# Reordering the head of a fused FFN kernel: where the adapter projections stand, when half of x is fetched, where the down adapter is split

### Which function is being tuned?

```
# layer 0, on x of 8 x 128 tokens, width 512; F = 1376, rank 16, 16 adapters
def lora_add(base, inp, A, B):
    Ab = A[layer_idx][lora_indices]; Bb = B[layer_idx][lora_indices]
    t = einsum('bri,bni->bnr', Ab, inp)
    return base + einsum('bor,bnr->bno', Bb, t) * SCALE
gate = lora_add(x @ W_gate.T, x, A_gate, B_gate)
up   = lora_add(x @ W_up.T,   x, A_up,   B_up)
act  = silu(gate) * up
down = lora_add(act @ W_down.T, act, A_down, B_down)
x = x + down @ dequant(int8 weights).T + bias
# layer 1: two routed low-rank layers on x, each base + top-2 gated adapters
x = x + L1_ffn(L1_cond(x))
```

### What was edited?

Five things move; what is computed stays the same.

- TensorE's order in the head was: chunk 0 half 0, projection of half 0, chunk 1 half 0, adapter products (0,0) and (1,0), projection of half 1, chunk 0 half 1. It becomes: chunk 0 half 0, chunk 1 half 0, both projections, first part of chunk 0 half 1, adapter product (0,0), second part, adapter products (1,0) and (0,1), chunk 1 half 1. Some PSUM banks are exchanged for that, and two waits on banks follow them.
- The ids are fetched after the first weights and the first tile of x; the second half of x waits for tile 3 of the first half instead of tile 1; the adapter matrices of chunk 1 are fetched ahead of the weights of chunk 2.
- The masked projection `TM` gets a second buffer; the lists of ScalarE and VectorE are put in the new order.
- The three ScalarE splits of the down adapter, all in chunk 6 before, stand one each in chunks 5, 6 and 7; VectorE's part stands behind `act_0` and `up_1` of chunk 7, no longer ahead of those of chunk 6.
- The router splits move from chunks 7 and 8 to 8 and 9, on VectorE behind `act_0` and `up_1`; the copy `SEL` moves from chunk 9 to 5.

```diff
--- before.py
+++ after.py
@@ -54,7 +54,7 @@
 SLOTS = 7
 T1, T2, T3, T4 = range(4)
 
-PLAIN_BANKS = {(0, 0): (4, 5), (1, 0): (6, 7), (0, 1): (0, 1), (1, 1): (4, 5), (2, 0): (0, 1), (2, 1): (6, 7)}
+PLAIN_BANKS = {(0, 0): (4, 5), (1, 0): (6, 7), (0, 1): (0, 1), (1, 1): (2, 3), (2, 0): (4, 5), (2, 1): (6, 7)}
 ITEMS = HALVES * FC
 LATE = 4
 TDB = (3, 4)
@@ -123,7 +123,7 @@
         wd_raw = ring("wd_raw", 186.5, 2, [P, D], F32, 2)
         ad_raw = at("ad_raw", 198.5, [P, B, FC, RANK])
         ADN = ring("ADN", 204, 4, [P, 2, HS * RANK], F32R, 0.5)
-        TM = at("TM", 206, [PAIR, 4, QT])
+        TM = ring("TM", 206, HALVES, [PAIR, 4, QT], F32, 8)
         TDM = at("TDM", 206, [P, TOK])
         bd_raw = at("bd_raw", 208, [HS * RANK, HALVES, D])
         TD1 = at("TD1", 208, [P, TOK], F32R)
@@ -224,9 +224,9 @@
             def load_x(k):
                 sp.dma_start(XF[:, k, half(0)], x[0, :, k, :]).then_inc(x_in[k], 16)
 
-            sp.dma_start(ids_sb[:, :], ids[0:1, :]).then_inc(ids_in, 16)
             load_w0(0)
             load_x(0)
+            sp.dma_start(ids_sb[:, :], ids[0:1, :]).then_inc(ids_in, 16)
             load_x(1)
             load_w0(1)
             load_x(2)
@@ -263,8 +263,8 @@
             load_a(0)
             load_a(1)
             load_b(0)
+            load_b(1)
             load_w(2)
-            load_b(1)
             for b in range(B):
                 sp.dma_start(ad_raw[:, b, :, :], a_dn[bass.DynSlice(who[b], 1)].rearrange("a p n -> p (a n)")).then_inc(ad_in, 16)
             load_b(2)
@@ -275,6 +275,8 @@
             load_wd(2)
             load_b(4)
             load_w(4)
+            sp.wait_ge(r_copy, 2)
+            sp.wait_ge(r_lo, 2)
             for b in range(B):
                 sp.dma_start(bd_raw[RANK * (b % HS):RANK * (b % HS) + RANK, b // HS, :],
                              b_dn[bass.DynSlice(who[b], 1)].rearrange("a r n -> r (a n)")).then_inc(bd_in, 16)
@@ -307,7 +309,7 @@
             nc.gpsimd.memset(f32(idle[:, :]), 0.0).then_inc(idle_zero, 1)
             nc.gpsimd.memset(warm[:, :], 0.0).then_inc(warm_zero, 1)
             nc.gpsimd.memset(f32(RT[:, :]), 0.0).then_inc(rt_zero, 1)
-            pool.wait_ge(x_in[1], 16)
+            pool.wait_ge(x_in[3], 16)
             pool.dma_start(cst[:, :], consts[:, :]).then_inc(cst_in, 16)
             for k in range(KD):
                 pool.dma_start(XF[:, k, half(1)], x[1, :, k, :]).then_inc(x_in[KD + k], 16)
@@ -354,8 +356,8 @@
 
             def rhs_gu(h):
                 act.wait_ge(t_masked, 4 * h + 4)
-                high(RGU[0:PAIR, h], TM[:, :, :]).then_inc(r_hi, 1)
-                high(RGU[2 * PAIR:3 * PAIR, h], TM[:, :, :]).then_inc(r_copy, 1)
+                high(RGU[0:PAIR, h], TM[h][:, :, :]).then_inc(r_hi, 1)
+                high(RGU[2 * PAIR:3 * PAIR, h], TM[h][:, :, :]).then_inc(r_copy, 1)
 
             def split_t(t):
                 act.wait_ge(tx_sum, t + 1)
@@ -369,7 +371,7 @@
                 nc.scalar.activation(sil[h][:, :], gate[:, :], ACT.Silu).then_inc(sil_done[h], 1)
 
             def seed(c):
-                act.wait_ge(sil_done[1], c) if c > PLAIN else act.wait_ge(act_done[0], PLAIN)
+                act.wait_ge(sil_done[1], c)
                 act.wait_ge(p1_done, c - PLAIN + 1)
                 high(Y[:, :], X[:, :]).then_inc(seeded, 1)
 
@@ -415,11 +417,11 @@
                 high(ADN[n % 4][:, 0, :].rearrange("p (b r) -> p b r", r=RANK), ad_raw[:, h * HS:(h + 1) * HS, f, :])
                 high(WDH[wd_slot(n)][:, :], wd_raw[n % 2][:, :]).then_inc(wd_hi, 1)
 
-            def split_bd():
+            def split_bd(j):
+                act.wait_ge(r_copy, 2)
+                act.wait_ge(r_lo, 2)
                 act.wait_ge(bd_in, 16 * B)
-                high(BD1[0:64, :, :], bd_raw[:, :, :])
-                high(BD1[64:128, :, :], bd_raw[:, :, :])
-                high(BD2[0:64, :, :], bd_raw[:, :, :]).then_inc(bd_hi, 1)
+                high((BD1[0:64], BD1[64:128], BD2[0:64])[j], bd_raw[:, :, :]).then_inc(bd_hi, 1)
 
             def split_rt(i):
                 act.wait_ge(rt_in, 16)
@@ -439,22 +441,24 @@
             split_x(2)
             split_x(3)
             split_w(1)
-            split_a(0)
             split_x(4)
             split_x(5)
+            split_a(0)
+            split_x(6)
+            split_x(7)
             split_a(1)
             split_b(0)
             rhs_gu(0)
             split_b(1)
-            split_x(6)
-            split_x(7)
+            rhs_gu(1)
             silu(0, 0)
             silu(1, 0)
-            rhs_gu(1)
-            for t in (T1, T2, T3, T4):
-                split_t(t)
+            split_t(T1)
             silu(0, 1)
             split_w(2)
+            split_t(T2)
+            split_t(T3)
+            split_t(T4)
             split_b(2)
             split_act0(0)
             split_wd(0)
@@ -494,10 +498,10 @@
                 else:
                     split_act1(FC + 1)
                     split_wd(FC + 1)
-                if c == 6:
-                    split_bd()
-                if c in (7, 8):
-                    split_rt(c - 7)
+                if c in (5, 6, 7):
+                    split_bd(c - 5)
+                if c in (8, 9):
+                    split_rt(c - 8)
             split_act0(FC - 1)
             silu(FC - 1, 1)
 
@@ -624,18 +628,16 @@
 
             def mask_t(h):
                 dve.wait_ge(t_done, h + 1)
-                if h:
-                    dve.wait_ge(r_copy, h)
                 for q in range(4):
                     p, r = q % 2, slice(q * PAIR, q * PAIR + PAIR)
-                    nc.vector.tensor_tensor(TM[:, q, :].rearrange("p (b n) -> p b n", b=2),
+                    nc.vector.tensor_tensor(TM[h][:, q, :].rearrange("p (b n) -> p b n", b=2),
                                             TGU[h][r, p * QT:(p + 1) * QT].rearrange("p (b n) -> p b n", b=2),
                                             pair_mask[r, 2 * p:2 * p + 2].unsqueeze(2).to_broadcast([PAIR, 2, P]), ALU.mult).then_inc(t_masked, 1)
 
             def rhs_gu(h):
                 dve.wait_ge(t_masked, 4 * h + 4)
                 dve.wait_ge(r_hi, h + 1)
-                rest(RGU[PAIR:2 * PAIR, h], TM[:, :, :], RGU[0:PAIR, h]).then_inc(r_lo, 1)
+                rest(RGU[PAIR:2 * PAIR, h], TM[h][:, :, :], RGU[0:PAIR, h]).then_inc(r_lo, 1)
 
             def sum_t(t):
                 k01, k23 = XF[:, 0:2], XF[:, 2:4]
@@ -706,32 +708,32 @@
             split_x(2)
             split_x(3)
             split_w(1)
-            split_a(0)
             split_x(4)
             split_x(5)
+            split_a(0)
+            split_x(6)
+            split_x(7)
             split_a(1)
-            split_b(0)
+            sum_t(T1)
             dve.wait_ge(cst_in, 16)
             mask_t(0)
+            split_b(0)
             rhs_gu(0)
+            mask_t(1)
             split_b(1)
-            split_x(6)
-            split_x(7)
+            rhs_gu(1)
             act_plain(0, 0)
             act_plain(1, 0)
-            sum_t(T1)
-            mask_t(1)
             sum_t(T2)
-            rhs_gu(1)
+            split_t(T1)
+            act_plain(0, 1)
+            split_w(2)
             sum_t(T3)
             sum_t(T4)
-            split_t(T1)
             split_t(T2)
-            act_plain(0, 1)
-            split_w(2)
             split_t(T3)
+            split_t(T4)
             split_b(2)
-            split_t(T4)
             split_act0(0)
             split_wd(0)
             act_plain(1, 1)
@@ -772,18 +774,18 @@
                 else:
                     split_act1(FC + 1)
                     split_wd(FC + 1)
-                if c == 6:
-                    dve.wait_ge(bd_hi, 1)
-                    rest(BD2[64:128, :, :], bd_raw[:, :, :], BD1[0:64, :, :]).then_inc(bd_lo, 1)
-                if c in (7, 8):
-                    dve.wait_ge(rt_hi, c - 6)
-                    for k in range(KD):
-                        last = rest(rt(c - 7, k, E, PAIR), rt_raw[:, c - 7, k, :], rt(c - 7, k, E))
-                    last.then_inc(rt_lo, 1)
-                if c == 9:
-                    nc.vector.tensor_copy(SEL[:, :], cst[:, C_SEL:C_SEL + P]).then_inc(sel_ready, 1)
                 act_0(c)
                 up_1(c)
+                if c == 5:
+                    nc.vector.tensor_copy(SEL[:, :], cst[:, C_SEL:C_SEL + P]).then_inc(sel_ready, 1)
+                if c == 7:
+                    dve.wait_ge(bd_hi, 3)
+                    rest(BD2[64:128, :, :], bd_raw[:, :, :], BD1[0:64, :, :]).then_inc(bd_lo, 1)
+                if c in (8, 9):
+                    dve.wait_ge(rt_hi, c - 7)
+                    for k in range(KD):
+                        last = rest(rt(c - 8, k, E, PAIR), rt_raw[:, c - 8, k, :], rt(c - 8, k, E))
+                    last.then_inc(rt_lo, 1)
 
             def down_rhs(h):
                 dve.wait_ge(tdn_done, (h + 1) * FC)
@@ -936,9 +938,9 @@
```

(21 more changed lines are left out.)

### What does the profiler show before the change?

How to read it: one execution, slowest core, us unless ns; L and a number is a source line. 1 busy time by engine, 2 the same in 40 slices (tenths; PEclk the granted TensorE clock), 3 DMA queues, 4 the chain that set the end, 5 groups by cost and what they waited for, 6 DMA issues and landing times.

```text
span 322.3 us, 4081 instructions
## 1 busy us (share of the span) xinstructions
PE 308.1 (96%) x1370; PEld 248.1 (77%) x1370; DVE 191.7 (59%) x379; ACT 147.2 (46%) x245; POOL 4.9 (2%) x13
## 2 busy tenths in 40 slices
PE   7694999999999998999999999999999999999995
PEld 5473788888888886888888878888887878778784
DVE  2465699744575738657565568854636475552444
ACT  4447396471656484665745554732306240310100
POOL 3200000000000000000000000000000000000000
PEclk9997799999999999999999999999999999999999
DMA  6834104431202030320103562305000000000303
GB/s 187 289 104 102 59 2 124 121 104 49 99 17 98 17 110 6 110 92 13 34 3 97 195 260 65 96 4 197 0 0 1 2 0 0 2 0 0 130 2 130
DMA packets 13142, 23.54 MB, mean 73 GB/s; under 512 B 2850, under 2 KB 6306, under 8 KB 12738
## 3 DMA queue, kind: packets, MB, share of 16 engines
q1 hardware_dynamic: 12722, 22.13, 21.4%
q0 software_dynamic: 400, 1.16, 1.1%
HBM read 21.18 MB, written 2.10 MB: 72 GB/s over the span
## 4 chain that ended last, share of the span: by engine, by line
PE 86%; SPq 4%; ACT 4%; DVE 3%; issue 2%; DMA 1%; ACTq 0%
PE bank L918 25%; PE bank L919 25%; PE bank L920 25%; PE bank L935 3%; ACT BGU L320 2%; PE bank L982 2%; PE bank L981 1%; SPq L240 1%; PE bank L1143 1%; PE bank L1144 1%; SPq L241 1%; ACT BD L320 1%; DVE XF L911 1%; SPq L248 1%; ACT RGU L320 1%
## 5 line engine op out<-in xcount | busy, mean ns | idle before, releaser
L918 PE MATMUL bank<-PH,WSH 128*128 128x512 f32 x88 | 34.6, 393 | 1.5 <-DVE act L670 1.5
L919 PE MATMUL bank<-PL,WSH 128*128 128x512 f32 x88 | 34.5, 392 | 0.0
L920 PE MATMUL bank<-PH,WSL 128*128 128x512 f32 x88 | 34.3, 389 | 0.0
L918 PE MATMUL bank<-PH,LH 128*128 128x512 f32 x80 | 31.6, 395 | 0.0
L920 PE MATMUL bank<-PH,LL 128*128 128x512 f32 x80 | 31.2, 389 | 0.0
L919 PE MATMUL bank<-PL,LH 128*128 128x512 f32 x80 | 31.1, 389 | 0.0
L919 PE MATMUL bank<-TXL,WSH 128*128 128x512 f32 x64 | 25.0, 391 | 0.0
L918 PE MATMUL bank<-TXH,WSH 128*128 128x512 f32 x64 | 25.0, 391 | 0.0
L920 PE MATMUL bank<-TXH,WSL 128*128 128x512 f32 x64 | 24.9, 389 | 0.0
L320 ACT ACTIVATE BGU<-b_raw 32x1024 fp32r<-32x1024 f32 x22 | 23.3, 1059 | 2.2 <-DMA b_raw<-in_b_gu 1.8
L586 DVE TENSOR_TENSOR BGU<-b_raw,BGU 32x1024 fp32r<-32x1024 f32 x11 | 13.4, 1217 | 15.2 <-ACT BGU L320 15.1
(11 more groups left out here) (172 smaller groups left out, 658.8 us busy)
## 6 DMA issues: line engine op xcount, KB each, us to landing
wd_raw<-in_w_dn SPq DMA_DIRECT2D x22, 256.0 KB, 2.7
w_raw<-in_w_gu SPq DMA_DIRECT2D x9, 512.0 KB, 3.6
l_raw<-in_l_w SPq DMA_DIRECT2D x2, 1536.0 KB, 6.2
out_t<-XF SPq DMA_DIRECT2D x8, 256.0 KB, 2.1
b_raw<-in_b_gu SPq DMA_DIRECT2D x88, 16.0 KB, 1.7
XF<-in_x SPq DMA_DIRECT2D x4, 256.0 KB, 5.4
XF<-in_x POOLq DMA_DIRECT2D x4, 256.0 KB, 6.0
q_sc<-in_q_scale SPq DMA_DIRECT2D x1, 1024.0 KB, 4.9
```

The source lines that it names most:

```text
L918: nc.tensor.matmul(bank, wh, mh, start=start, stop=False, skip_group_check=True)
L919: nc.tensor.matmul(bank, wh, ml, start=False, stop=False, skip_group_check=True)
L920: return nc.tensor.matmul(bank, wl, mh, start=False, stop=stop, skip_group_check=True)
```

### What were the times without the change?

| what | value |
|---|---|
| median of 3 executions | 324.7 us (323.93 to 324.8) |
| profiled execution, its own time | 324.34 us |
| span of the profile | 322.3 us |
| TensorE busy (PE) | 308.1 us, 96%, 1370 matmuls |
| VectorE busy (DVE) | 191.7 us, 59% |
| ScalarE busy (ACT) | 147.2 us, 46% |
| granted TensorE clock, mean | 0.989 |
| DMA | 23.54 MB, mean 73 GB/s |

### What was expected?

TensorE, busy for 96% of the span, was taken to set the end. Gains of 7.1 + 2.4 + 1.5 = 11.0 us at most, less 1 us of new waits, gave 324.7 - 10 = 314.7 us, range 312.3 to 318.5 us.

### Faster or slower?

The edit saved 3.8% of the run time.

The kernel after takes 312.07 us (median of 4, 312.0 to 312.32) against 324.51 us for the kernel before on the same chip (median of 4, 323.93 to 324.8): ratio 0.962, 95% interval 0.9603 to 0.9637, so 12.4 us faster. The profiled execution took 312.08 us with a span of 310.3 us, 12.0 us shorter than the 322.3 us of before.

A forecast was written before the change was run, and what follows sets the result against it.

The forecast's parts named there:

- adapter waits in the head: In the head, TensorE's waits of 2.9, 1.8 and 2.4 us for split adapter data would be filled: 7.1 us gained.
- slow TensorE clock: From 28 to 36 us the granted clock falls to 0.57; without gaps it should stay up: 16 x 0.15 = 2.4 us.
- wait in chunk 6: TensorE's 1.5 us wait for chunk 6's product, behind the down adapter's splits, would go once the splits are spread.
- new waits: Before chunk 3, nearly full VectorE and the later fetch of x's second half would give back 1 us.
- the later half of x: In the head, x's second half is fetched later; counted only as a risk, within the 1 us given back.
- The strongest way to the other side: x's second half lands after TensorE reaches the second projection: 5 us gap, slow clock, chunk 3 delayed, 327 us; slower: 0.05.

### Why was the prediction right in its direction and wrong in its size?

**The main cause.** The reordered head gives TensorE work that needs nothing of the adapters (chunk 1 and chunk 0 of the other half) while the chain of gathers, ScalarE's and VectorE's splits of the adapter data runs. With everything of the change but this order, the kernel took 323.05 us; with it, 312.07 us. So 11.0 of the 12.4 us are the order's, or need it. Four kernels, all with the down adapter's and the router's splits at their new places, separate the order of the head from the order of fetches (medians, us):

| | fetches as before | fetches as after |
|---|---|---|
| head's order as before | 322.78 | 323.05 |
| head's order as after | 313.04 | 312.07 |

The head's order gives 9.7 us with the old fetches and 11.0 us with the new ones. The new fetches give nothing under the old head and about 1.0 us under the new one. The splits alone give 1.6 us (322.78 us against 324.4 us, the median of the 12 executions of the kernel before that ran with these kernels).

**What was forecast.** The prediction said 10 us faster, 314.7 us, with 11.0 us as the most that could be had and 312.3 us as the lower end of the range. Measured were 12.4 us in the medians and 12.0 us in the spans, and 312.07 us lies 0.2 us below that range. The terms, in us, as the two traces have them:

| term | forecast | measured | from |
|---|---|---|---|
| adapter waits in the head | 7.1 | 8.5 | distances between starts |
| slow TensorE clock | 2.4 | 2.0 | waits of the kernel before filled with idle matmuls |
| chunk 0 | 0 | 1.04 | its last matmul, 13.32 to 12.28 us |
| wait in chunk 6 | 1.5 | 1.8 | distances between starts |
| new waits | -1.0 | -1.4 | 1.28 us wait, plus 0.16 |
| sum | 10.0 | 11.94 | |

The other 0.5 us of the 12.4 lie outside the traced spans or are the difference between a profiled execution and a median. The mechanism was right: waits filled, clock kept up, a wait in chunk 6 removed, a little given back to VectorE. Two steps failed, both too small: the adapter waits, taken at 7.1 us for 8.5, and the order of fetches, given no gain for about 1 us.

**The first step that failed: the waits were read too small.** The prediction summed the three largest waits as printed, 2.9 + 1.8 + 2.4 = 7.1 us, and left a fourth of 0.2 out. A printed wait begins where the matmul's duration ends, and that duration (0.39 us) is longer than the pitch at which matmuls follow each other (0.23 us), so each interruption costs about 0.16 us more than it prints. The rows of the kernel before (its last matmul of chunk 0 started at 13.32 us, the last ahead of the adapter products at 24.70 us):

```profile
16.62 0.50 PE L918 MATMUL bank<-PH,AH 128*128 128x512 f32 x1 [2.91 <-DVE AL L586]
24.70 0.39 PE L920 MATMUL bank<-PH,WSL 128*128 128x512 f32 x1
26.91 0.71 PE L935 MATMUL bank<-RGU,BGU 96*128 96x256 f32 x4 [1.82 <-DVE RGU L586]
30.02 1.22 PE L935 MATMUL bank<-RGU,BGU 96*128 96x256 f32 x4 [2.40 <-DVE BGU L586]
31.43 0.76 PE L918 MATMUL bank<-PH,AH 128*128 128x512 f32 x1 [0.20 <-DVE PL L586]
```

Counted from start to start: 13.32 to 16.62 us less one pitch is 3.07 us; 24.70 to 26.91 is 1.98 us; 26.91 to 31.43 us, in which eight small matmuls stood that take about 1.1 us at the full clock, is 3.4 us: 8.5 us in all. Of the 1.4 us that this is more than 7.1, the fourth wait is 0.2, the four interruptions are 0.6, and 0.5 are the four small matmuls at 30.02 us, which ran at half the clock (1.22 us for 0.74 with the clock up). The same holds in chunk 6, where 1.54 us were printed and 1.80 us were gained. With the splits of the down adapter and of the router moved and nothing else changed, the kernel before went from 324.4 to 322.78 us, so this term is shown by itself.

**The second step that failed: the fetch order was given no gain.** The prediction took "the later half of x" only as a risk. With the new head and the old order of fetches the kernel took 313.04 us (executions from 312.33 to 313.86) for 312.07 us (312.0 to 312.32), so it was worth about 1 us. In the profiled execution of the kernel before ScalarE waited for tiles 2 and 3 of the first half of x until 9.49 us; after, it splits both from 8.36 us with no wait. ScalarE's rows, before and then after:

```profile
9.49 1.28 ACT L320 ACTIVATE PH<-XF 128x512 fp32r<-128x512 f32 x2 [1.54 <-DMA XF<-in_x]
```
```profile
8.36 1.27 ACT L322 ACTIVATE PH<-XF 128x512 fp32r<-128x512 f32 x2
```

Chunk 0 ended 1.04 us earlier, and since no wait stood behind it in the new order, that went straight to the end. But this 1.04 us is partly the luck of two executions. Over the seven kernels profiled, once each, the last matmul of chunk 0 started at 12.32, 12.66, 13.32 and 13.73 us with the old fetches and at 12.28, 12.32 and 12.65 us with the new ones. One kernel with the old fetches, the one before with only its splits moved, was nearly as early as the kernel after; ScalarE waited for tiles 2 and 3 only until 8.47 us there:

```profile
12.32 0.40 PE L1029 MATMUL bank<-PH,WSL 128*128 128x512 f32 x1
```

The means are 13.0 and 12.4 us, which is 0.6 us. So the old order makes chunk 0 end late in some executions and not in others, and my estimate for this term, from these starts and from the medians, is 0.6 to 1.0 us. A likely reason is that with the old order the fetches of x's second half and of tiles 2 and 3 share the DMA engines (they were busy for 0.99 of 6.5 to 14 us before and 0.88 after); that is argued, not shown. How much the ids' place and the place of x's second half each gave was not tried.

Under the old head the same fetch order gave nothing, as the table above shows: the wait for the split adapter matrix fell from 2.9 to 0.4 us and the next wait rose from 1.8 to 5.9 us. A head start is worth what the work behind it can carry on.

**The clock was right in kind, and in size too when it is counted alike.** In the kernel before the granted clock was 0.57 from 28 to 36 us, in its parts 1.00 up to 28 us and 0.50 from 29 to 35 us, that is 1.2 instead of 2.4 GHz; from 25.5 us until it had fallen, by 29 us, TensorE had worked for 0.71 us. With idle matmuls in the waits and the second projection starting when it did before, the clock stayed at 1.00 and the kernel took 322.33 us: 2.1 us less. The 2.4 us of the prediction counted all 16 matmuls of the stretch; four of them are the small ones that ran slowly inside a wait, 0.5 us, which cost nothing as long as the wait is there and which the table counts with the waits. The Trainium skill, page "TensorE: Matmul & The Clock Gate", section "Part 1: The HAM clock gate", says that a waiting TensorE falls to half rate and works itself up again. The trace agrees: the pitch of the second projection was 0.43 us at first and 0.23 us at its end.

**What was given back.** The prediction allowed 1 us for VectorE's full list, and that step held, a little low at 1.4 us: one wait of 1.28 us came at 42 us, where VectorE was busy for 7.90 of 8 us. When the split that TensorE waited for was moved forward, that wait went and one of 0.8 us came at chunk 3; the time was 311.87 against 312.07 us, which is not told apart. So what TensorE still waits for in this head is VectorE's work; other orders of VectorE's list were not tried. The strongest way to the other side, that x's second half would land too late for the second projection, did not happen: its tiles were split by 18.1 us and the second projection began at 20.8 us.

### What carries over to other kernels?

When one engine waits several times in a row for the same chain of other engines, those waits are one cost: here, making one piece arrive earlier moved the wait to the next place, and independent work put into them removed them. Price a wait from start to start, not as it is printed, and give the time of a slow clock a term of its own, without what ran slowly inside a wait. When a change takes traffic away from the moment in which the first operands are fetched, give that a gain as well as a risk, and look at more than one execution before you size it.

### What was not expected of the hardware?

The 14 idle matmuls at the start took 5.07 us in the execution of the kernel before and 5.88 us in that of the kernel after, though nothing about them had changed; over all seven profiled kernels they took 4.96 to 5.99 us. In the kernel after they ended so late that chunk 0 began at 7.04 us, though the high part of its first tile was there at 5.62 us:

```profile
1.32 5.88 PE L1017 MATMUL bank<-idle 128*128 128x512 f32 x14 [1.32 <-POOL idle L309]
7.04 0.39 PE L1024 MATMUL bank<-PH,WSH 128*128 128x512 f32 x1
```

That cost next to nothing. In the kernel after with one split of chunk 2 moved forward they took 4.96 us and chunk 0 began at 6.12 us, but its last matmul started at 12.32 us, for 12.28.

From 2.77 us on, three of them in the kernel before took 1.48 us together and six in the kernel after 2.76 us, both a pitch of 0.43 us, while the row of the granted clock shows 1.00 there: in these first microseconds that row doesn't show the slow rate. The same page of the Trainium skill, in the same section, says that the number of slow matmuls at the start differs from execution to execution of one kernel; the traces fit that, though each kernel was profiled only once here.

Where the clock falls in the old head also differs. In the kernel before with only its splits moved, the head's order being the same, it fell already in the first wait, from 14 us on, and again later:

```profile
14.00:20.00 6.00, 4.46 (x11) 3.49 (x12) 2.50 (x4) 3.02 (x5) 0.00 (x0) 0.57 0.35 95
20.00:28.00 8.00, 7.55 (x31) 5.78 (x29) 4.11 (x6) 4.84 (x6) 0.00 (x0) 0.90 0.50 140
28.00:36.00 8.00, 5.35 (x17) 4.25 (x18) 5.02 (x6) 2.90 (x5) 0.00 (x0) 0.79 0.25 82
```

That first wait was 2.8 us long; in the kernel before it was 2.9 us, and the clock stayed up. The additional fall cost nothing at the second projection, which began at 31.39 us for 31.43: the slow matmuls ran in time that TensorE would otherwise have waited.

The executions of the kernel before lie 0.9 us apart (323.93 to 324.8), those of the kernel after 0.3 us. Twelve more of the kernel before lie 1.9 us apart (323.25 to 325.13): seven with a mean granted clock of 0.984, median 324.6 us, and five with 0.988 or 0.989, median 323.9 us. That a head without gaps also makes the times steadier fits this, but was not tested.
